# One product of a matrix of ones with diagonal matrices of the maxima, in place of eight small matmuls per step

## What was changed

After the reduction VectorE multiplies `negIB`, repeated four times, by the maxima, repeated along the row, and so writes four diagonal matrices of minus the maxima side by side (`DG`, 128x512 bf16). It waits for its own reduction first (`s_red`). TensorE multiplies a 128x128 matrix of ones by `DG`: each output row is the row of minus the maxima. One matmul of 512 columns for each half replaces four of 128 columns. The ones are written once, by a memset that TensorE waits for in the first step.

```diff
+    s_red, s_one = sem("la_reduced"), sem("la_ones")
...
+        DG = sb("DG", [P, 2, 4, P], BF16)
+        onesB = sb("onesB", [P, P], BF16)
...
                 def subtract_max(n):
                     pe.wait_ge(s_m, n + 1)
+                    if n == 0:
+                        pe.wait_ge(s_one, 1)
                     for jh in range(2):
-                        for q in range(4):
-                            last = mm(ps[:, 2 * (n % 2) + jh, q * P:(q + 1) * P], m[:, n % 2, q:q + 1].to_broadcast([P, P]), g.negIB[:],
-                                      start=False, stop=True, skip_group_check=True)
-                        last.then_inc(s_ready[jh], 1)
+                        mm(ps[:, 2 * (n % 2) + jh], onesB[:], DG[:, n % 2].rearrange("p q c -> p (q c)"), start=False, stop=True,
+                           skip_group_check=True).then_inc(s_ready[jh], 1)
...
+                nc.vector.memset(onesB[:], 1.0).then_inc(s_one, 1)
                 for u in range(FIRST):
                     keep_unit(u)
                 halves_max(0)
                 for n in range(N):
                     dve.wait_ge(s_tr, n + 1)
-                    nc.vector.reduce_max(m[:, n % 2], XT.rearrange("p (q j) -> p q j", q=4), AX.X).then_inc(s_m, 1)
+                    nc.vector.reduce_max(m[:, n % 2], XT.rearrange("p (q j) -> p q j", q=4), AX.X).then_inc(s_red, 1)
+                    dve.wait_ge(s_red, n + 1)
+                    nc.vector.tensor_tensor(DG[:, n % 2], g.negIB[:].unsqueeze(1).to_broadcast([P, 4, P]),
+                                            m[:, n % 2].unsqueeze(2).to_broadcast([P, 4, P]), ALU.mult).then_inc(s_m, 1)
                     if n + 1 < N:
                         halves_max(n + 1)
```

## What the kernel has to compute

```python
AC = jnp.einsum('bhid,bhjd->bhij', Q, K)
BD = ...                       # Q times Er, shifted by the relative position
scores = (AC + BD) / math.sqrt(dk)
attn = jax.nn.softmax(scores, axis=-1)
out = jnp.einsum('bhij,bhjd->bhid', attn, V)
```

## Baseline

| | |
|---|---|
| median of 3 runs | 931.21 us (931.09 to 935.11) |
| the profiled execution's own time | 935.66 us |
| its span in the profile | 933.9 us |
| TensorE (PE) busy | 818.1 us (88%) |
| VectorE (DVE) busy | 475.4 us (51%) |
| ScalarE (ACT) busy | 336.9 us (36%) |
| mean granted TensorE clock | 0.952 |
| from 39 to 254 us: PE, DVE, ACT busy | 203.10, 131.27, 140.73 us of 215.00 |
| granted clock from 39 to 254 us | 1.00 |

### One profiled run, no edit

One profiled execution on the slowest core, in us unless ns is written; L12 is line 12 of the kernel. 1 busy time (PEld: TensorE's weight loads), 2 busy tenths in 40 slices (PEclk: granted clock), 3 DMA queues, 4 the chain that ended last, 5 costly groups with the idle time before them and its releaser, 6 DMA issues. The chain is left out here.

```text
span 933.9 us, 19487 instructions
## 1 busy us (share of the span) xinstructions
PE 818.1 (88%) x7380; PEld 546.3 (58%) x7381; DVE 475.4 (51%) x1095; ACT 336.9 (36%) x568; POOL 148.2 (16%) x155
## 2 busy tenths in 40 slices
PE   4799999999979987999997869956899999999994
PEld 2466666666668874666665655434455565556552
DVE  7766566565446644666765865400233433344331
ACT  5666666666524443555542232101011111111110
POOL 4000000000003431000000220471012222222221
PEclk9999999999969997999997989987999999999997
DMA  5200000000012672785822009622122222222221
GB/s 204 84 2 2 2 3 2 2 2 3 2 40 67 130 152 57 97 107 68 111 25 85 0 3 364 243 103 80 41 38 42 39 43 45 45 40 40 45 40 17
DMA packets 68490, 58.81 MB, mean 63 GB/s; under 512 B 5505, under 2 KB 60105, under 8 KB 68433
## 3 DMA queue, kind: packets, MB, share of 16 engines
q1 hardware_dynamic: 60512, 47.60, 21.9%
q0 software_dynamic: 7152, 9.38, 6.1%
q10 hardware_dynamic: 768, 1.02, 0.4%
HBM read 35.02 MB, written 22.95 MB: 62 GB/s over the span
## 5 line engine op out<-in xcount | busy, mean ns | idle before, releaser
L1125 DVE TENSOR_REDUCE fa_m<-ps 128x2 bf16<-128x512 f32 x128 | 81.8, 685 | 35.2 <-PE ps L1023 34.5
L1374 POOL DMA_INDIRECT out<-ex_Y,ex_to x39 | 60.6, 1553 | 230.9 <-DVE ex_Y L1617 228.0
L1105 ACT ACTIVATE fa_PT<-ps 128x1024 f32<-128x1024 f32 x64 | 65.5, 1024 | 67.7 <-PE ps L1041 67.7
L1442 PE MATMUL ps<-ex_WG,ex_xT 128*128 x156 | 78.0, 623 | 4.9 <-ACT ex_xT L1495 0.6
L618 ACT ACTIVATE la_PT<-ps 128x512 f32<-128x512 f32 x128 | 69.5, 595 | 33.1 <-PE ps L524 33.1
L1597 DVE TENSOR_TENSOR ex_hd<-ps,ex_sl 128x512 f32<-128x512 f32 x39 | 27.0, 692 | 102.4 <-PE ps L1442 102.4
L1455 PE MATMUL ps<-ex_WD,ex_hT 128*128 x312 | 73.8, 379 | 0.9 <-DVE ex_hT L1601 0.9
L1442 PE MATMUL ps<-ex_WU,ex_xT 128*128 x156 | 74.1, 597 | 0.0
L1455 PEld LDWEIGHTS ps<-ex_WD,ex_hT 128*128 128x128 f32 x312 | 59.2, 190 | 25.3 <-issue 19.3
L651 DVE TENSOR_REDUCE la_m<-ps 128x4 bf16<-128x512 bf16 x64 | 44.3, 692 | 47.8 <-PE ps L517 46.8
L632 DVE CAST V<-ps 96x512 bf16<-96x512 f32 x64 | 43.9, 687 | 37.5 <-PE ps L489 37.5
(11 more groups left out here) (259 smaller groups left out, 1447.2 us busy)
## 6 DMA issues: line engine op xcount, KB each, us to landing
QK<-qk_parts SPq DMA_DIRECT2D x96, 128.0 KB, 4.7
qk_parts<-pj_parts SPq DMA_DIRECT2D x16, 384.0 KB, 2.8
expert_in<-SG SPq DMA_DIRECT2D x1, 5070.0 KB, 16.2
ex_XR<-expert_in SPq DMA_DIRECT2D x39, 130.0 KB
ex_WG<-in_e_gate SPq DMA_DIRECT2D x8, 512.0 KB, 9.1
ex_WU<-in_e_up SPq DMA_DIRECT2D x8, 512.0 KB, 9.3
ex_WD<-in_e_down SPq DMA_DIRECT2D x8, 512.0 KB, 9.7
out<-HS SPq DMA_DIRECT2D x4, 512.0 KB, 3.1
```

Of the source, the lines that this page charges most:

```text
L1105: nc.scalar.activation(PT[:, grp % 2, k:k + 2], ps[:, 2 + 2 * (hp % 2):4 + 2 * (hp % 2)].rearrange("p k (j i) -> p k j i", j=2), ACT.Exp, ...
L1125: nc.vector.reduce_max(m[:, par, h], ps[:, h % 2].rearrange("p (f j) -> p f j", f=2), AX.X).then_inc(s_max, 1)
L1374: nc.gpsimd.indirect_dma_start(out=outs, out_offset=bass.IndirectOffsetOnAxis(ap=to[:, n:n + 1], axis=0), in_=Y[:, n], in_offset=None, com ...
L1442: last = mm(ps[:, bk + n], xT[:, n, cc], w[:, bass.ds(e + cc * F, F)], start=cc == 0, stop=cc == 1)
```

## A guess before measuring

It took the first attention's steps to be bound by the chain of transposes, reduction and subtraction. Terms of +30, +5 and -2 gave about +33 us; with a little taken off it predicted 961 us, 950 to 970 holding it 8 times in 10.

## On the chip

The kernel now needs 3.1% more time.

The changed kernel takes 962.27 us (median) against 934.02 us before in the same comparison: a ratio of 1.0306, 95% interval 1.0284 to 1.0327. It is slower by about 28 us.

The account below looks back on a forecast made before the run.

Parts of the forecast that it names:

- 33 us of counted terms: Whole kernel: +30 us for steps without weighing, +5 for steps with it, -2 for TensorE, about +33 us in sum.
- the terms for the two kinds of steps: First attention: 40 steps without weighing add 0.74 us each, 30 us; 24 with weighing add 0.19 each, 5 us.
- the 2 us taken off for TensorE: First attention, subtraction: two wide matmuls span about 0.59 us against 0.62 for eight, saving at most 2 us in all.
- the 3 us taken off for a faster product: VectorE's product: a little off the sum, as all-bf16 may run somewhat faster than the row with an operand in PSUM.
- TensorE's own gain: First attention, subtraction: same 2 x 512 columns streamed, so at most 0.03 us a step, 2 us in all.
- The product costs about the 681 ns of another tensor-tensor operation of the same size: VectorE, between reduction and subtraction: the added 128x512 product takes about as long as the nearest profiled row, 681 ns.
- The chain grows by 0.74 us: First attention, reduction to subtraction: product plus wait adds 0.74 us, all showing in 40 steps without weighing, 30 us.
- the handover between VectorE's two instructions: VectorE, between reduction and product: the wait for the reduction's own result, estimated at 0.06 us.
- 0.55 us of slack: 24 steps with weighing: reduction done at about 185.4, TensorE subtracts at 185.95, so only 0.19 us each shows, 5 us.
- The stages behind the first attention only move: Rest of the kernel after the first attention: later stages shift in time, with no gain or loss counted.

## Afterwards

### Why the prediction was right

The prediction was a slowdown of about 30 us, to 961 us, from 33 us of counted terms and a little taken off. The kernel took 962.27 us. The mechanism held, but that the two times are 1.3 us apart is in part luck: the terms for the two kinds of steps were 1.4 and 4.6 us too high, the 2 us taken off for TensorE and the 3 us taken off for a faster product came only to some 0.4 us, and the kernel before took 2.8 us more in the comparison (934.02 us) than the 931.21 us from which the prediction started.

**The main cause is that VectorE's product stands between the reduction of the maxima and the subtraction that TensorE waits for.** It takes 692 ns, the handover from the reduction adds 0.03 us, and each of the first attention's 40 steps without weighing (in which TensorE does not also multiply probabilities by values) grew by 0.72 us, 28.6 us together, of the 28.99 us by which the first attention grew. With the same product made at the same place but waited for by nobody, and the eight matmuls as before, the kernel took 934.47 us (ratio to the kernel before 0.9991); with the product waited for and the eight matmuls still kept it took 964.16 us (ratio 1.0316). Both together leave neither VectorE's added load (44 us) nor TensorE's new form a part in the loss.

**TensorE's own gain, at most 0.03 us a step or 2 us in all: right as a bound, too large as a term.** Eight matmuls of 128 columns stream what two of 512 stream. The new pair spans 0.61 us against 0.62. With the wide matmuls and no product, so that 1 is subtracted in place of each maximum, the kernel took 934.09 us (ratio 0.9988, interval 0.9971 to 1.0006), the stage 0.4 us less than before. The Trainium skill, "TensorE: Matmul & The Clock Gate", section "Back-to-back issue gap", gives N / 2.4 + 2.5 ns between isolated matmuls at full clock; an estimate from that page, 447 ns for the eight and 432 for the two, agrees: the distance from the first of them to the next matmul went from 0.46 to 0.44 us. The same section has 81 ns at N = 128 and 131 ns at N = 512 for a sustained stream with weight loads; an estimate from these, 648 and 262 ns, is not what the trace shows.

**The product costs about the 681 ns of another tensor-tensor operation of the same size: right, measured 692.** The deduction of a little for an all-bf16 product was not borne out. A float addition of 128x512 in SBUF elsewhere in the changed kernel takes 692 ns as well. With the product halved to 256 columns, so that half of the columns lose 1 and not their maximum, it took 425 ns and the kernel 954.04 us. The Trainium skill, "VectorE: DVE Perf Modes", section "What auto-detection actually checks", gives the doubled bf16 rate to tensors with a step of one; here each maximum is repeated along the row, a step of zero, and the trace shows no doubling. That the step is the reason no run here isolates. The same page, in its section "The TRN2 errata", has (N + 151) / 0.96 ns for a float tensor-tensor operation; an estimate by that formula is 691 and 424 ns, against 692 and 425 measured.

**The chain grows by 0.74 us, with 0.06 for the handover between VectorE's two instructions: slightly too much.** From the start of the reduction to the subtraction it was 0.75 us before and 1.47 after, so 0.72; the second instruction of VectorE starts 0.03 us after the first ends. Over 40 steps that is 28.6 us and not 30.

**In the 24 steps with weighing 0.55 us of slack leave 0.19 us exposed, 5 us in all: mis-sized, measured 0.4 us.** The subtraction did come 0.19 us later. But the prediction counted only the slack ahead of the subtraction. Behind it the next matmul, with which TensorE prepares a later step, has to wait for ScalarE's copy of the weighed output, because it overwrites the same PSUM bank. Its weight load starts 0.11 to 0.12 us after that copy, and about 1.20 us after the weighing began, in the kernel before, in the changed one, with the wide matmuls and no product, and with the product waited for by the eight matmuls. Before the change this left 0.20 us of waiting behind the subtraction: the next matmul started 0.66 us after it, where 0.46 is enough in other steps. Ahead of the subtraction the rows give 0.53 us (1.28 us after the reduction began, where 0.75 is enough). So 0.53 + 0.20 = 0.73 us of slack stood against 0.72 us of growth, a narrow fit. Two details bear this out. In the last two such steps between reductions, with no later step left to prepare and so nothing waiting for the copy, the step did grow by 0.19 us, which is the 0.4 us. And with the product made twice, steps with weighing at full clock grew from 3.73 to 4.42 us, as long as the others.

**The stages behind the first attention only move: fits.** The growth is inside the first attention; 28.25 us between the medians stand against 28.99 us in the stage. The profiled executions differ by 25.8 us, the rest of the program being 4.0 us shorter after the last reduction (677.2 against 681.2), which no step of the change explains and which is within what runs of one kernel differ by (931.09 to 938.19 us before).

### What to carry to other kernels

Count the matmuls of a change by the columns that they stream, not by their number: here eight of 128 and two of 512 took the same to within 0.02 us, so there was nothing to pay for the product with. Before work is moved to an engine that is half idle, ask where in the order it goes: 0.69 us of VectorE per step was free beside the chain (934.47 us) and cost 28 us inside it (962.27 us). And where steps differ, take the slack of each kind separately and follow it past the next instruction, to the wait behind it.

### What the runs showed of the hardware

- A product of bf16 in SBUF with one operand repeated with step zero took as long as a float addition of the same size in SBUF: 692 ns for 128x512 in both, and 425 ns for the product of 128x256.
- TensorE's clock can fall between short waits. With waits of 0.96 us ahead of the weight loads in the steps without weighing the granted clock stayed at 1.00 (changed kernel, 39 to 283 us); with the product made twice, and waits of 1.69 us there, it fell to 0.50 (1.2 GHz) again and again, a mean of 0.84 in most of the stage, and the kernel took 1043.7 us where the chain alone would give about 1008, an estimate from 962.27 and the 46 us expected of the second product. That the longer waits are the reason is inferred: no run here changed the waits and the clock apart. The Trainium skill, "TensorE: Matmul & The Clock Gate", section "What's actually happening", describes a gate between full and half rate set by how busy TensorE has recently been; the levels 1.00 and 0.50 in the trace agree.
- Idle time that the profile labels "issue" can hold a wait on another engine, and the label need not be its size: 0.19 us before the change and 0.52 us with the wide matmuls and no product held the same wait of some 0.20 us for ScalarE's copy, as the next matmul started 0.66 us after the subtraction in both.
